# DLRM tower on one core: TensorE's work taken quad by quad instead of in pairs of quads, and the 128x128 products of the first two MLP layers cut into four 128x32 column tiles

## What was changed

`multiply`, `add` and the side work now follow each other in every quad in the same order, and lists that were spread over even quads are spread over all quads of the same stretch. Each product of layers 1 and 2 outside the tail's layer 2 is issued as four products of 32 output rows each.

```diff
--- before.py
+++ after.py
@@ -208,7 +208,6 @@
 
 
 
-
 SIDE = [[] for _ in range(ALL_QUADS)]
 BEFORE = []
 
@@ -222,8 +221,7 @@
 
 def place_pairs(g, first, pairs, steps):
 
-    for n, step in enumerate(steps):
-        SIDE[g * N_QUADS + 2 * (first + n * pairs // len(steps))].append(step)
+    place(g, 2 * first, 2 * pairs, steps)
 
 
 for _c in range(2):
@@ -298,11 +296,6 @@
         place(_g, 35, 1, turn(_g, 9))
 
 
-def sums_first(n):
-
-    return (n - 1) % N_QUADS in TILE_ENDS or sum(step[0] != "turn" for step in SIDE[n]) < 2
-
-
 def quad_of(step):
 
     return -1 if step in BEFORE else next(n for n in range(ALL_QUADS) if step in SIDE[n])
@@ -630,17 +623,12 @@
                 if step[1] == 0 and is_last(step[1], step[2]):
                     for c in range(2, HOT_CHUNKS):
                         first_parts(c)
-            for n in range(0, ALL_QUADS, 2):
+            for n in range(ALL_QUADS):
                 if n == N_QUADS:
                     act.wait_ge(s_mlp_w, 5 * 16)
-                if n >= 1 and sums_first(n):
+                if n >= 1:
                     z_out(n - 1)
                 for step in SIDE[n]:
-                    side(step)
-                if n >= 1 and not sums_first(n):
-                    z_out(n - 1)
-                z_out(n)
-                for step in SIDE[n + 1]:
                     side(step)
             z_out(ALL_QUADS - 1)
             for m in range(3):
@@ -757,8 +745,10 @@
                 if t == 0:
                     pe.wait_ge(s_dense, 16 * (g + 1))
                 pe.wait_ge(s_z_out, g * Z_TILES + t + 1)
-                return pe.matmul(ps, w1_sb[:, t, m * P:(m + 1) * P], z_t[:, z_slot(g, t), :],
-                                 start=start, stop=stop)
+                for j in range(P // E):
+                    mm = pe.matmul(ps[E * j:E * j + E], w1_sb[:, t, m * P + E * j:m * P + E * j + E],
+                                   z_t[:, z_slot(g, t), :], start=start, stop=stop)
+                return mm
 
             def layer3(g):
 
@@ -814,8 +804,9 @@
                         pe.wait_ge(s_drained, use("layer2", g, m))
                         if g == 0:
                             pe.wait_ge(s_first_relu, sum(t > 0 for t in EARLY_TILES[g]))
-                    mm = pe.matmul(shared_ps[:], w2_sb[:, k, m * P:(m + 1) * P], h1_sb[:, k, :],
-                                   start=(k == 0), stop=(k == N_M1 - 1))
+                    for j in range(P // E):
+                        mm = pe.matmul(shared_ps[E * j:E * j + E, :], w2_sb[:, k, m * P + E * j:m * P + E * j + E],
+                                       h1_sb[:, k, :], start=(k == 0), stop=(k == N_M1 - 1))
                     if k == N_M1 - 1:
                         mm.then_inc(s_filled, 1)
                 if step[0] == "layer3":
@@ -861,19 +852,13 @@
 
             for step in BEFORE:
                 side(step)
-            for n in range(0, ALL_QUADS, 2):
+            for n in range(ALL_QUADS):
                 multiply(n)
                 if n == FIRST_EARLY:
                     pe.wait_ge(s_mlp_w, 5 * 16)
-                if n >= 1 and sums_first(n):
+                if n >= 1:
                     add(n - 1)
                 for step in SIDE[n]:
-                    side(step)
-                multiply(n + 1)
-                if n >= 1 and not sums_first(n):
-                    add(n - 1)
-                add(n)
-                for step in SIDE[n + 1]:
                     side(step)
 
             def tail_layer1(m, t):
```

## The computation

```python
e = jnp.stack([tbl_0[ids[:, 0]], ..., tbl_39[ids[:, 39]]], axis=1)       # 2048 x 40 x 32
vi = e[:, _I_IDX, :]; vj = e[:, _J_IDX, :]                               # 780 pairs
z = jnp.einsum('bke,kef,bkf->bk', vi, W, vj)
h = jnp.concatenate([z, dense_ctx], axis=1)
h = jnp.maximum(h @ W_top1 + b_top1, 0.0)
h = jnp.maximum(h @ W_top2 + b_top2, 0.0)
y = h @ W_top3
```

## The kernel as it stood

| what | value |
|---|---|
| time, median of 3 runs | 675.95 us (675.94 to 676.33) |
| the profiled execution's own time, its span | 675.14 us, 673.4 us |
| TensorE busy | 644.1 us (96%) |
| VectorE busy | 544.2 us (81%) |
| ScalarE busy | 72.8 us (11%) |
| GpSimd busy | 454.1 us (67%) |
| share of the chain that ended last: PE, DVE | 71%, 7% |
| TensorE busy of 80 us, from 500 to 580 us | 79.96 us |
| VectorE busy in the same stretch | 56.73 us |
| TensorE busy of 60 us, from 60 to 120 us | 52.88 us |
| VectorE busy in the same stretch | 55.38 us |
| VectorE's product of half a quad (L721), mean | 1219 ns |
| TensorE's granted clock, mean | 0.992 |

### Its profile

The page is one execution under the profiler, slowest core; times in us unless marked ns, Lnnn a source line. Parts: engine busy times, 40 slices in busy tenths (PEclk is TensorE's granted clock), DMA queues, the critical chain, the costliest instruction groups (busy, mean ns, idle before and its releaser), DMA issues.

```text
span 673.4 us, 12064 instructions
## 1 busy us (share of the span) xinstructions
PE 644.1 (96%) x5260; PEld 200.2 (30%) x5260; DVE 544.2 (81%) x537; ACT 72.8 (11%) x114; POOL 454.1 (67%) x472
## 2 busy tenths in 40 slices
PE   8878989999999999999999999999999999999998
PEld 5322322222222233222323333322223333223233
DVE  4969979888888999789977979887885677777771
ACT  5210101000011010110011101101011101001002
POOL 7777777777777777777777777777777777730000
PEclk9989979999999999999999999999999999999999
DMA  5671202210001021100110000000000010000000
GB/s 141 170 243 42 44 13 45 44 15 14 15 14 17 14 44 26 32 14 15 22 36 16 15 15 13 14 14 14 15 14 16 14 15 14 13 10 0 1 1 0
DMA packets 18692, 20.74 MB, mean 31 GB/s; under 512 B 8303, under 2 KB 16175, under 8 KB 18384
## 3 DMA queue, kind: packets, MB, share of 16 engines
q0 software_dynamic: 14848, 7.63, 8.2%
q1 hardware_dynamic: 3646, 12.07, 5.6%
q10 hardware_dynamic: 146, 0.27, 0.1%
HBM read 19.89 MB, written 0.05 MB: 30 GB/s over the span
## 4 chain that ended last, share of the span: by engine, by line
PE 71%; DVE 7%; POOL 2%; issue 1%; DMA 0%; ACT 0%; DVEq 0%
PE u_ps L845 23%; PE z_ps L857 20%; PE shared_ps L760 15%; DVE prod L721 6%; PE shared_ps L784 4%; PE shared_ps L817 3%; PE u_ps L839 3%; POOL rows L558 2%; PE shared_ps L794 2%; DVE onehot L687 1%; PE u_ps L899 1%; PE u_ps L760 1%; DMA rows<-tbl,ids_sb 0%; PE shared_ps L767 0%; ACT h_sb L654 0%
## 5 line engine op out<-in xcount | busy, mean ns | idle before, releaser
L721 DVE TENSOR_TENSOR prod<-u_ps,e_t 128x1024 f32<-128x1024 f32 x400 | 470.8, 1219 | 104.0 <-PE u_ps L845 69.3
L558 POOL DMA_INDIRECT rows<-tbl,ids_sb x464 | 453.3, 977 | 142.3 <-issue 140.5
L845 PE MATMUL u_ps<-e_t,w_sb 32*128 32x512 f32 x1440 | 205.6, 640 | 15.2 <-DVE prod L721 13.3
L857 PE MATMUL z_ps<-prod,ones 128*32 128x512 f32 x1600 | 199.3, 602 | 0.0
L760 PE MATMUL shared_ps<-z_t,w_sb 128*128 128x512 f32 x210 | 103.4, 617 | 0.0
L845 PEld LDWEIGHTS u_ps<-e_t,w_sb 32*128 32x128 f32 x1440 | 56.9, 183 | 138.8 <-DVE prod L721 87.9
L857 PEld LDWEIGHTS z_ps<-prod,ones 128*32 128x32 f32 x1600 | 39.5, 109 | 143.5 <-DVE prod L721 83.2
L784 PE MATMUL shared_ps<-onehot,tab 125*32 125x512 bf16 x1074 | 69.4, 390 | 3.9 <-DVE onehot L687 3.2
L687 DVE TENSOR_SCALAR onehot<-idh,row_no 125x2048 bf16<-125x2048 f16 (+2 forms) x118 | 70.7, 635 | 0.0
L760 PEld LDWEIGHTS shared_ps<-z_t,w_sb 128*128 128x128 f32 x210 | 35.9, 189 | 64.8 <-issue 53.5
L784 PEld LDWEIGHTS shared_ps<-onehot,tab 125*32 125x32 bf16 x1074 | 28.0, 98 | 51.0 <-issue 18.1
(11 more groups left out here) (41 smaller groups left out, 79.7 us busy)
## 6 DMA issues: line engine op xcount, KB each, us to landing
rows<-tbl,ids_sb POOLq DMA_INDIRECT x464
idh<-ids_half SPq DMA_DIRECT2D x9, 500.0 KB
w_sb<-w SPq DMA_DIRECT2D x1, 1792.0 KB
w_sb<-w_int SPq DMA_DIRECT2D x1, 1152.0 KB, 10.5
w_sb<-w_int SPq DMA_DIRECT2D x1, 896.0 KB
w_sb<-w_int SPq DMA_DIRECT2D x1, 640.0 KB, 8.1
z_t<-hot_tables SPq DMA_DIRECT2D x1, 531.2 KB
w_sb<-w SPq DMA_DIRECT2D x1, 512.0 KB
```

The source lines that it names most:

```text
L558: pool.indirect_dma_start(out=rows[:, slot, t * FPC + f, :], out_offset=None, in_=tables[ORDER[FPC * c + f]], in_offset=bass.IndirectOffse ...
L721: dve.tensor_tensor(prod[:, n % PROD_SLOTS, 2 * half:2 * half + 2, :], u_ps[:, bank:bank + 2, :], e_i, ALU.mult).then_inc(s_prod, 1)
L845: mm = pe.matmul(u_ps[:, half_banks(n, r), :], w_sb[E * r:E * r + E, q * P:(q + 1) * P], e_t[E * r:E * r + E, e_slot(g, QUADS[q][0]), :], ...
L857: mm = pe.matmul(z_ps[E * unit:E * unit + E, :], ones[:, E - FPC - FPC * pos:2 * E - FPC - FPC * pos], prod[:, n % PROD_SLOTS, unit, :], s ...
```

## Measured

The edit cost 1.4% of the run time.

The changed kernel takes 685.76 us, median of 4 runs (683.82 to 687.71), against 676.14 us for the kernel before: ratio 1.0142, 95% interval 1.0122 to 1.0161. It is 9.6 us slower. The direction was forecast; the time lies 0.8 us above the upper end of the range. In the two later series of runs the kernel before took 676.12 and 676.01 us, so their times can be set beside these.

The account below looks back on a forecast made before the run. TensorE was taken to bound the kernel, so its phases were summed: 675.95 less 4 for switching, less 4 for waits on VectorE, plus 12 for stalls, about 680 us; predicted 679.5 us, range 672.5 to 685.

Parts of the forecast that it names:

- The stalls: 14 places in groups 1 to 3 where TensorE waits for ScalarE's read-out of the shared PSUM tile: 12 us added.
- The switching: TensorE's phase changes: a pair of quads with two steps goes from 5.91 to 5.86 us; about 4 us saved in all.
- evener side work should take away about 4 us: TensorE's 13.3 us of waits for VectorE's products before multiplies: evener side work removes about 4 us.

## Afterwards

### Why the prediction was right in direction and wrong in size

**The main cause of the 9.6 us.** The change spreads the lists of side work up to the quad that holds a turn, so in 14 quads a turn (13) or layer 3 (1) meets a list's last step on the one PSUM tile that all side work shares. TensorE must wait until that step's sum has been read out, 0.77 to 0.90 us a time. Twelve turns waited 10.3 us for ScalarE in the trace after, and none before; layer 3 waited 0.8 us. Two runs show it from both sides. The kernel before, with nothing but these 14 meetings added, takes 689.51 us, 13.4 us more; 10.9 us of it are waits for ScalarE, and longer waits for gathered rows are in it too. The changed kernel, with nothing but the add put between the step and the turn in these 14 quads, takes 676.73 us, 9.0 us less, and no difference from the 676.01 us of the kernel before can be measured (ratio 1.0011, 0.9999 to 1.0023).

**The stalls were forecast, and rightly:** 14 of them at 0.85 us, 12 us. Twelve waited for ScalarE at a turn, one at layer 3, and one was hidden behind a longer wait for gathered rows. The thirteen took 11.1 us in the trace, 0.85 each.

**The switching was right phase by phase,** 5.91 against 5.86 us a pair, and TensorE's busy time fell by 3.4 us where 4 was forecast. (The sum took some 55 pairs of quads; the program has 50 with two or more steps of layers 1 and 2, and 11 with one.) With the column tiles alone the kernel took 673.09 us, 3.0 us less. The Trainium skill, page TensorEngine Tiling (Array Packing), section Key Properties, says that changing the tiling mode drains the engine. The trace agrees: a lone add lasts 1.00 us to the start of a full 128x128 step and 0.88 to 0.89 to that of a column-tiled one, so a change costs some 0.12 us here. With full tiles in the new order the kernel took 703.79 us, so there the tiles are worth 18.0 us: each of the 111 quads that hold such steps would change mode once more.

**The step that failed is "evener side work should take away about 4 us" of TensorE's waits for VectorE.** Those waits, before multiplies, went from 13.3 to 12.5 us, 0.8 less. With 0.8 in place of 4 the sum gives 683.2 us; the 2.6 us that are then still missing are more than covered by the waits for gathered rows, which the sum put at nothing and which rose by 4.3 us, from 4.4 to 8.7 (next part). The sum looked only at quads with side work. It missed what the pairs did for the odd quads without it: two adds (1.86 us) stood between two multiplies and covered VectorE's 1.22 us for half a quad, and in the new order a lone add (1.0 us) does not. With the lists left on even quads and the new order, the kernel took 697.20 us, 24.1 more than with tiles alone, and its waits for VectorE before the multiplies were 37.9 us. The evener lists win that back and little more. The same trade appears when the last quad of each list is left free: the meetings go, the waits for VectorE rise to 18.1 us, and the kernel takes 678.62 us.

**A second thing that the sum left out: the gathers set a time in the middle of the kernel.** GpSimd issues gathers without a pause for any other engine (all but 2 us of its 142 us of idle time is its own issue), and the turn in the 28th quad of the second group waits for rows in the kernel before already. What TensorE gains ahead of it is waited away. In the traces of the kernel before, of tiles alone, of the changed kernel and of the one with the add moved, this turn starts at:

```profile
275.27 0.66 PE L794 MATMUL shared_ps<-eye,rows 128*128 128x128 f32 x4 [1.30 <-DMA rows<-tbl,ids_sb]
```

```profile
275.84 0.66 PE L796 MATMUL shared_ps<-eye,rows 128*128 128x128 f32 x4 [2.73 <-DMA rows<-tbl,ids_sb]
```

```profile
276.02 0.80 PE L784 MATMUL shared_ps<-eye,rows 128*128 128x128 f32 x4 [2.12 <-DMA rows<-tbl,ids_sb]
276.76 2.09 PE L836 MATMUL u_ps<-e_t,w_sb 32*128 32x512 f32 x8
278.77 1.55 PE L848 MATMUL z_ps<-prod,ones 128*32 128x512 f32 x8
280.15 1.03 PE L749 MATMUL shared_ps<-z_t,w_sb 128*32 128x512 f32 x8
```

```profile
276.22 0.66 PE L791 MATMUL shared_ps<-eye,rows 128*128 128x128 f32 x4 [3.35 <-DMA rows<-tbl,ids_sb]
276.80 1.99 PE L843 MATMUL u_ps<-e_t,w_sb 32*128 32x512 f32 x8
278.72 1.86 PE L855 MATMUL z_ps<-prod,ones 128*32 128x512 f32 x8
280.41 1.03 PE L756 MATMUL shared_ps<-z_t,w_sb 128*32 128x512 f32 x8
```

The four kernels stand within 1 us of each other there, whatever they had gained. In the last two, the multiply and the add behind the wait take 280.15 - 276.76 = 3.39 and 3.61 us, where 1.95 is usual: some 1.5 us more, at a mean granted clock of 0.57 and 0.62 from 276 to 280 us (below). In the traces this is most of why the kernel with the add moved is not faster than the one before: at the multiply three quads after this turn it is 2.0 us behind the kernel with tiles alone (284.29 against 282.27), and at the end 3.1 (spans of 674.2 and 671.1 us).

This turn also shows why evener lists could not bring 4 us. The waits for VectorE before multiplies behind it, in the kernel before and in the changed one, from the view of waits of that stretch (from 275.9 and from 276.6 us to the end):

```profile
PE u_ps L845 <- DVE prod L721: 2.6, 6, 0.6
```

```profile
PE u_ps L836 <- DVE prod L709: 2.6, 6, 0.6
```

Only 2.6 of the 13.3 us lay behind this turn, and none of them went. The 0.8 us were won ahead of it (9.9 us of waits, where there were 10.7), and what is won there the turn's wait takes back.

**The books, from the traces.** At this turn the changed kernel is 0.7 us late (276.02 against 275.27), and at its end 10.4 (spans of 683.8 and 673.4 us). Of the 9.7 us in between, 10.3 are waits for ScalarE in the twelve meetings that lie behind this turn, and about 1.5 are the lower clock. The tiles alone gained 2.9 us there (0.6 us late at this turn, 2.3 early at the end). By this estimate 0.8 us are left for the order and the evener lists together. The order's cost and the lists' gain, some 24 us each and neither of them in the sum, nearly cancel; that the forecast came as near as it did is so far luck.

### What to carry to other kernels

When steps are spread more evenly over slots, look at where each list now ends: if it ends in the slot of the next user of the same buffer, every such end costs the eviction plus the hand-offs, 0.77 to 0.90 us of waiting here. Put work that doesn't use the buffer (here an add of 0.88 us) between them. A saving ahead of a wait that another engine sets (here the gathers, at 275 us) brings nothing; count only what lies behind it. Before taking work out of pairs, ask which waits the doubled phase was covering in slots that have nothing else. If phases of one tile mode stand side by side, cut the full product into the mode of its neighbours: here that was worth 18.0 us.

### What the runs showed of the hardware

TensorE's clock fell after short waits, and not after each of them. The windows of each engine from 276 to 280 us give the granted clock (columns: window, its length, busy us and count of PE, PEld, DVE, ACT and POOL, then the clock as a share of 2.4 GHz, DMA share, GB/s), first in the changed kernel, then with tiles alone:

```profile
276.00:280.00 4.00, 3.98 (x20) 1.34 (x24) 1.09 (x1) 0.59 (x1) 3.09 (x4) 0.57 0.11 16
```

```profile
276.00:280.00 4.00, 4.00 (x36) 1.30 (x35) 2.36 (x2) 0.59 (x1) 3.09 (x4) 1.00 0.10 16
```

The changed kernel had been idle for 2.12 us before its turn, and stood mostly at the lower level of 1.2 GHz for the next 4 us; with tiles alone it had been idle for 2.73 us, and stayed at 2.4 GHz. In the kernel before with the 14 meetings added it had been idle for 2.41 us, and the granted clock of the same 4 us was 0.57 again. So behind a wait of this size the next phases may take some 1.5 us more, or not; what tells the cases apart was not tried.

Four 128x32 column tiles kept the pace of one 128x128 product in float32: 3.57 us for four products and 3.63 for the full ones, although the weight loads and matmuls are four times as many.
